# Window attention with a group norm and residual: output matrix and transposes on array quarters, values on column halves

### Which function is being tuned?

```python
v = group_norm(x, 32 groups)
Q, K, V = (einsum('bchw,oc->bohw', v, w) for w in (wq, wk, wv))   # 128 -> 64 channels
attn = softmax(Qw @ Kw.T * 64 ** -0.5)                           # per window, 49 x 49
ow = attn @ Vw                                                   # back to the image, 64 channels
y = einsum('bchw,oc->bohw', ow, wo)                              # 64 -> 128 channels
out = x + y * inv + (bn_beta - bn_mean * inv)                    # inv = bn_gamma / sqrt(bn_var + eps)
```

### What does the change do?

Five edits. The output matrix is computed in eight 64 x 64 products in place of four with 128 output channels. The transposes become 16 plain products of 49 x 49 with the identity, on quarters of the array, in place of four 128 x 128 transposes, and write the banks of the scores; they wait for the difference of the next octet, and the next scores wait for the copy of the probabilities. The values are computed on the two column halves of the array, in 48 products in place of 24. VectorE takes the difference right behind the maximum, ahead of the statistics. The bank tp_ps serves one small transpose at the start alone.

```diff
...
 
 
         qk_ps = ps("qk_ps", [P, 2, 512])
+
         sc_ps = ps("sc_ps", [P, 2, 512])
-        pt_ps = ps("pt_ps", [P, 512])
+        tp_ps = ps("tp_ps", [P, 512])
         v_ps = ps("v_ps", [P, 512])
         y_ps = [ps(f"y_ps{j}", [P, 512]) for j in range(2)]
...
                 if there(k + SCORE_LEAD, last):
                     maximum(g, k + SCORE_LEAD)
                     next(between, None)
+                if there(k + SCORE_LEAD, last):
+                    below_maximum(g, k + SCORE_LEAD)
+                    next(between, None)
                 if stat is not None:
                     take_stats(*stat[:3], stat[3])
-                    next(between, None)
-                if there(k + SCORE_LEAD, last):
-                    below_maximum(g, k + SCORE_LEAD)
                     next(between, None)
                 if stat is not None:
                     take_stats(*stat[:3], stat[4])
...
                 act.wait_ge(pt_done, OCTETS * g + n + 1)
                 if n >= 2:
                     act.wait_ge(o_done, OCTETS * g + n - 1)
-                nc.scalar.activation(pt[n % 2][:, :, :],
-                                     pt_ps[:, :].rearrange("p (b t) -> p b t", t=PAD)[:, :, 0:TOK],
+                nc.scalar.activation(pt[n % 2][:, :, :].rearrange("p (d c) t -> p c d t", c=2),
+                                     sc_ps[:, :, :].rearrange("p c (d t) -> p c d t", t=P)[:, :, :, 0:TOK],
                                      ACT.Copy).then_inc(pt_copied, 1)
 
             def copy_values(g, n):
...
                         last = nc.tensor.matmul(out, stat[s], move[m], start=i == 0, stop=i == 2)
                 return last
 
-            def transposes(g, n):
+            def transposes(g, n, end):
                 pe.wait_ge(norm_done, RING * g + n + 1)
-                if n > 0:
+
+                pe.wait_ge(sub_done, RING * g + min(n + SCORE_LEAD - TURN_LEAD + 1, end))
+                if n + SCORE_LEAD - TURN_LEAD >= end:
+
                     pe.wait_ge(pt_copied, RING * g + n)
+                pe.nop(nofuse=True)
                 for d in range(HALF):
-                    last = nc.tensor.transpose(pt_ps[:, d * P:(d + 1) * P],
-                                               pnorm[n % 2][:, 2 * d:2 * d + 2, :].rearrange("p a t -> p (a t)"),
-                                               id_sb[:, :])
+                    h, e = d // 2, d % 2
+                    for a in range(2):
+                        for c in range(2):
+                            rows = slice(PAD * c, PAD * c + TOK)
+                            last = nc.tensor.matmul(sc_ps[PAD * a:PAD * a + TOK, c, P * d:P * d + TOK],
+                                                    pnorm[n % 2][rows, 4 * h + 2 * e + a, 0:TOK], id_sb[rows, rows],
+                                                    start=True, stop=True)
                 last.then_inc(pt_done, 1)
 
             def project(g, n):
...
                 j, w = tile_of(n)
                 for b in range(PAIRS):
                     slot = w + 4 * (b % HALF) + 2 * (b // HALF)
-                    pair = [part[j][:, slot:slot + 2, :].rearrange("p w t -> p (w t)") for part in (xh, xl)]
-                    last = split_products([v_ps[:, b * MID:(b + 1) * MID]], [pair], [(w_hi[2][:, :], w_lo[2][:, :])])
+
+                    pair = [[part[j][:, slot + a, :] for part in (xh, xl)] for a in range(2)]
+                    last = split_products([v_ps[PAD * a:PAD * (a + 1), b * MID:(b + 1) * MID] for a in range(2)],
+                                          pair, [(w_hi[2][:, :], w_lo[2][:, :])] * 2)
                 last.then_inc(v_done, 1)
 
             def scores(g, n):
                 pe.wait_ge(qk_copied, RING * g + n + 1)
                 if n > 0:
                     pe.wait_ge(sub_done, RING * g + n)
+                if n > SCORE_LEAD - TURN_LEAD:
+
+                    pe.wait_ge(pt_copied, RING * g + n - (SCORE_LEAD - TURN_LEAD))
                 pe.nop(nofuse=True)
                 for b in range(HALF):
                     for c in range(2):
...
 
             def output(g, n):
                 pe.wait_ge(o_copied, RING * g + n + 1)
+                if n > 0:
+                    pe.wait_ge(y_added, 2 * (RING * g + n))
+                pe.nop(nofuse=True)
                 half = QCOL // 2
                 for c in range(2):
-                    for h in range(2):
-                        if c == 0 and n > 0:
-                            pe.wait_ge(y_added, 2 * (RING * g + n - 1) + h + 1)
-                        rows = slice(PAD * h, PAD * (h + 1))
-                        last = nc.tensor.matmul(y_ps[h][:, c * half:(c + 1) * half], woT[rows, :],
-                                                ot[n % 2][rows, c * half:(c + 1) * half], start=True, stop=True)
-                        if c == 1:
-                            last.then_inc(y_done, 1)
+                    for m in range(2):
+
+                        for h in range(2):
+                            rows, outs = slice(PAD * h, PAD * (h + 1)), slice(MID * m, MID * (m + 1))
+                            last = nc.tensor.matmul(y_ps[h][outs, c * half:(c + 1) * half], woT[rows, outs],
+                                                    ot[n % 2][rows, c * half:(c + 1) * half], start=True, stop=True)
+                            if c == 1 and m == 1:
+                                last.then_inc(y_done, 1)
 
             def step(g, k, end=RING + PROJECT_LEAD):
...
                 if there(k + OUTPUT_LEAD, end):
                     output(g, k + OUTPUT_LEAD)
                 if there(k + TURN_LEAD, end):
-                    transposes(g, k + TURN_LEAD)
+                    transposes(g, k + TURN_LEAD, end)
 
             pe.wait_ge(w_loaded, 16 * 10)
             for n, w_sb in enumerate((wq_sb, wk_sb, wv_sb)):
```

More of the change, by code:

```diff
@@ L500, in _ @@
             dve.wait_ge(tops_turned, 1)
-            link(nc.vector.tensor_reduce(top[:, :], pt_ps[0:3, 0:P], AX.X, ALU.max))
+            link(nc.vector.tensor_reduce(top[:, :], tp_ps[0:3, 0:P], AX.X, ALU.max))
             link(nc.vector.tensor_scalar(top[:, :], top[:, :], 1.0 / AMAX_RANGE, AMAX_RANGE, ALU.max, ALU.min))
@@ L789, in _ @@
             pe.wait_ge(tops_ready, 1)
-            nc.tensor.transpose(pt_ps[0:3, 0:P], tops[:, :], id_sb[:, :]).then_inc(tops_turned, 1)
+            nc.tensor.transpose(tp_ps[0:3, 0:P], tops[:, :], id_sb[:, :]).then_inc(tops_turned, 1)
             pe.wait_ge(powers_ready, 1)
```

### Where does the old version spend its time?

How to read it: one execution, slowest core, us unless ns; L and a number is a source line. 1 busy time by engine, 2 the same in 40 slices (tenths; PEclk the granted TensorE clock), 3 DMA queues, 4 the chain that set the end, 5 groups by cost and what they waited for, 6 DMA issues and landing times.

```text
span 2424.8 us, 139444 instructions
## 1 busy us (share of the span) xinstructions
PE 2290.8 (94%) x57351; PEld 1733.9 (72%) x57351; DVE 1974.4 (81%) x4342; ACT 1948.9 (80%) x3077; POOL 1660.7 (68%) x1546
## 2 busy tenths in 40 slices
PE   0499999999999999999999999999999999999998
PEld 0277777777777777777777777777777777777776
DVE  8878888888888888888887888888888888866666
ACT  0388878888788887888888888888878888888886
POOL 1377767677677776777766777667767677677775
PEclk9999999999999999999999999999999999999999
DMA  9667766677667776777766777667767777455552
GB/s 340 248 240 270 272 258 260 255 269 271 248 261 274 278 277 240 267 268 274 271 255 256 278 271 272 253 260 271 272 257 267 266 278 272 168 183 186 185 185 107
DMA packets 110779, 611.25 MB, mean 252 GB/s; under 512 B 13088, under 2 KB 13408, under 8 KB 110688
## 3 DMA queue, kind: packets, MB, share of 16 engines
q1 hardware_dynamic: 110688, 610.42, 67.3%
HBM read 404.85 MB, written 205.52 MB: 252 GB/s over the span
## 4 chain that ended last, share of the span: by engine, by line
PE 91%; issue 4%; DVE 2%; ACT 1%; POOL 1%; DMA 0%; ACTq 0%; DVEq 0%; SPq 0%; POOLq 0%
PE qk_ps L679 23%; PE y_ps L760 18%; PE v_ps L679 16%; PE pt_ps L687 12%; PE qk_ps L747 11%; PE sc_ps L729 10%; DVE moments L376 1%; ACT qk L597 0%; DVE stats L474 0%; POOL xl L279 0%; ACT pt L608 0%; DMA xs<-x_dram 0%; POOL xh L285 0%; ACT xn L588 0%; ACT ot L624 0%
## 5 line engine op out<-in xcount | busy, mean ns | idle before, releaser
L292 POOL TENSOR_TENSOR pnorm<-prob,rinv 128x392 f32<-128x392 f32 x512 | 432.2, 844 | 674.2 <-DVE rinv L416 674.2
L279 POOL TENSOR_TENSOR xl<-xn,xh 128x784 f16<-128x784 f32 x512 | 834.6, 1630 | 0.6
L427 DVE SCALAR_TENSOR_TENSOR os<-y_ps,bias,xs 128x392 f32<-128x392 f32 x1024 | 628.5, 614 | 19.3 <-PE y_ps L760 12.9
L365 DVE BATCH_NORM_STATS2 stats<-st 128x392 f32 (+1 forms) x992 | 543.5, 557 | 4.4 <-DMA st<-x_dram 4.3
L397 DVE TENSOR_REDUCE smax<-sc_ps 128x8 f32<-128x392 f32 x512 | 289.2, 565 | 314.8 <-PE sc_ps L729 301.1
L588 ACT ACTIVATE xn<-xs,gn 128x784 f32<-128x784 f32 x428 | 467.1, 1092 | 63.2 <-issue 63.2
L285 POOL CAST xh<-xn 128x784 f16<-128x784 f32 x512 | 438.4, 856 | 78.9 <-ACT xn L588 78.9
L624 ACT ACTIVATE ot<-qk_ps 128x392 f32<-128x392 f32 x512 | 270.7, 529 | 270.0 <-PE qk_ps L747 270.0
L760 PE MATMUL y_ps<-ot,woT 64*128 64x196 f32 x4096 | 483.5, 355 | 0.9 <-DVE os L427 0.9
L597 ACT ACTIVATE qk<-qk_ps 128x784 f32<-128x784 f32 x512 | 421.6, 823 | 77.1 <-PE qk_ps L679 24.3
L679 PEld LDWEIGHTS v_ps<-w_hi,xh 128*128 128x128 f16 x4096 | 358.0, 98 | 166.3 <-issue 166.3
(11 more groups left out here) (78 smaller groups left out, 3182.9 us busy)
## 6 DMA issues: line engine op xcount, KB each, us to landing
xs<-x_dram SPq DMA_DIRECT2D x256, 784.0 KB, 5.3
out_dram<-os SPq DMA_DIRECT2D x256, 784.0 KB, 3.7
st<-x_dram SPq DMA_DIRECT2D x248, 784.0 KB, 6.7
id_sb<-ident_dram SPq DMA_DIRECT2D x1, 64.0 KB, 4.2
wo_sb<-wo_dram SPq DMA_DIRECT2D x2, 32.0 KB, 3.6
wq_sb<-wq_dram SPq DMA_DIRECT2D x1, 32.0 KB, 5.5
wk_sb<-wk_dram SPq DMA_DIRECT2D x1, 32.0 KB, 5.1
wv_sb<-wv_dram SPq DMA_DIRECT2D x1, 32.0 KB, 4.7
```

The source lines that it names most:

```text
L279: nc.gpsimd.tensor_tensor(slots(xl[j], w), windows(xn[j], w), slots(xh[j], w), ALU.subtract).then_inc(xl_ready, 1)
L292: nc.gpsimd.tensor_tensor(pnorm[n % 2][:, :, 0:TOK], prob[n % 2][:, :, :], rinv[n % 2][:, :].unsqueeze(2).to_broadcast([P, PAIRS, TOK]), A ...
L365: ins = nc.vector.bn_stats(stats[:, strip, c, :], st[slot][:, c * QCOL:(c + 1) * QCOL])
L427: nc.vector.scalar_tensor_tensor(po, y_ps[h][:, 0:QCOL].rearrange("p (i c) -> p i c", i=WIN), bias[:, :], px, ALU.add, ALU.add).then_inc(y ...
```

### How fast was the old version?

| what | value |
|---|---|
| time, median of 3 runs (lowest to highest) | 2424.06 us (2421.43 to 2429.48) |
| profiled execution: its time; its span | 2426.58 us; 2424.8 us |
| TensorE matmul busy | 2290.8 us (94%) |
| VectorE busy | 1974.4 us (81%) |
| ScalarE busy | 1948.9 us (80%) |
| GpSimd busy | 1660.7 us (68%) |
| mean granted TensorE clock | 0.991 |
| TensorE's share of the chain that ended last | 91% |

### What happened to the run time?

Slower: a run takes 1.1% more time than it did.

The changed kernel takes 2449.76 us (2449.1 to 2454.37), the kernel before 2424.31 us in the same comparison. The ratio is 1.0107, with a 95% interval of 1.0085 to 1.0128: the change costs 1.1%.

The account below looks back on a forecast made before the run. The prediction took TensorE's step of about 4.47 us, repeated 512 times, to bound the kernel; three small terms together took 0.06 us off it, 31 us in all, giving 2393 us, range 2325 to 2455 us.

Parts of the forecast that it names:

- What bounds the kernel: TensorE, busy 94% of the span, sets the pace with a step of about 4.47 us per octet, 512 times.
- the hidden gain of the output matrix: Output work on quarters runs 0.1 to 0.2 us shorter per step, hidden by the transposes' wait for VectorE's subtraction.
- The three small terms: Project-to-values hand-over, values products and transposes in TensorE's step: together 0.06 us off each step.
- the hand-over from project to values: Between TensorE's last project pair and values, now on the same column halves: 0.09 us may go.
- the values themselves: TensorE's values group, 48 half-width products instead of 24: stays within 0.05 us of its 0.81 us either way.
- the transposes at most 0.08 shorter: TensorE's transposes as 32 records take 0.51 us instead of 0.59, possibly no gain once the drain is counted.
- The sum: Over all 512 steps of TensorE, 0.06 us off each gives 31 us, for a time of 2393 us.
- The rival for the slow side: Loads pace the values, 0.84 us; late subtraction; net 0.08 us a step, 41 us, 2465 us; slower by over 0.3%: 0.23.

### Why the gain of the step did not reach the time

**The main cause.** The transposes were moved into the banks of the scores, and so wait for VectorE's difference. That one wait takes back what the rest of the change gives. With the transposes alone put back (full width, own bank, no such wait) the kernel took 2344.8 us, 3.3% less than before the change; with the same transposes and the wait put ahead of them, 2439.6 us. So 94.8 us hang on the wait. In the two traces 54 us of them lie in the 17 undisturbed groups of 16 steps (67.5 us a group without the wait, 70.7 with it) and 37 in the 14 groups in which an image's statistics are closed or loops change. The changed kernel took 2449.8 us, against 2424.3 before; it lies 10 us above the run with the wait alone, mostly by its longer start (88.1 us for the first 16 steps, against 76.0).

**What bounds the kernel, and the hidden gain of the output matrix: right.** The forecast said that the output matrix on quarters would gain nothing, since maximum and difference, 1.1 us back to back, hold the transposes at 1.9 us behind the scores. Measured: 1.92 us, the transposes 0.09 us behind the end of the difference. With the output matrix alone put back, 16 steps took 70.79 us against 70.78 with the whole change. The size was right too: with the transposes at full width and no wait, the stretch from scores to transposes was 1.72 us against 1.86 before, 0.14 less, where the forecast had 0.1 to 0.2. Only 0.05 of it stands between output and transposes (0.82 us against 0.87); 0.12 stands between attended values and output (0.47 against 0.60), and the scores took 0.03 more.

**The three small terms: each as forecast, their net partly by luck.** The forecast took 0.06 us off the step: 0.09 for the hand-over from project to values, the values themselves within 0.05, the transposes at most 0.08 shorter, and nothing lost between scores and transposes. Measured from start to start of the groups, as medians over 400 to 1900 us:

| group, us | before | after |
|---|---|---|
| project | 1.14 | 1.05 |
| values | 0.80 | 0.85 |
| scores to transposes | 1.86 | 1.92 |
| transposes | 0.59 | 0.51 |
| step | 4.40 | 4.33 |

The three terms together took off 0.12 us (0.10 less, 0.05 more, 0.07 less), twice the 0.06. The stretch from scores to transposes, which the forecast kept at 1.9 us, gave back 0.06: it had been read in the one step of four that was longer (4.47 us, with 1.93 in this stretch), where the common step had 1.86. So the common step fell by 0.065 us because two errors cancelled. With the values alone put back the step is 4.38 us.

**The sum: this step failed.** It read "512 x 0.06 = 31 us", every step alike and nothing outside the steps. Neither held: the loop's turn, the start and the ends of images were put at nothing.

- *The turn of the loop.* TensorE's program loops every four steps, and the turn lies behind the transposes. Before, four long transposes whose operands were ready stood there, and no time is lost between transposes and project; the fourth step was 0.07 us longer, nearly all of it between its scores and its attended values (0.46 us in place of 0.40). Now TensorE is held at the wait, then has 32 short records, and then the turn: 0.33 us more in every fourth step, 4.66 against 4.33. In a group of 16 steps that is 1.33 us, and it eats the 0.065 us that each step gained: 70.78 us against 70.68. With the turn alone moved behind the long project group, in the same order of work, 16 steps took 69.45 us and the kernel 2418.0, which is 31.7 us less. So the cost belongs to where the loop turns and not to its number of instructions. The Trainium skill, Runtime: NRT & Kernel Launch, section "Instruction fetch mechanics", says that branching breaks the sequential fetch ahead. This case shows a cost at the branch, 0.33 us where the engine was held just before it and none where long work covers it, and does not show what the sequencer does in that time. It is no fetch by DMA: TensorE's queue for instructions (q8) moved no packet from 170 to 2400 us. Of the 0.33 us, 0.12 appear with the wait and four long transposes, the rest with 32 short records behind it; a run with the short records and no wait was not made.
- *The start.* The first 16 steps take 15.4 us more. TensorE runs through code there for the first time, it stops inside groups of products where the program has no wait, and these stops grow with the code. The kernels, by what of the change was put back or moved:

| kernel | packets of q8, 16 KB each: in all (until 180 us) | stops inside groups before 175 us | first 16 steps |
|---|---|---|---|
| before | 10 (9) | 1.4 us | 72.7 us |
| transposes put back, with the wait | 13 (12) | 4.3 us | 76.0 us |
| transposes put back, without it | 13 (12) | 4.3 us | 76.6 us |
| values put back | 14 (12) | 7.3 us | 84.4 us |
| output matrix put back | 15 (14) | 9.3 us | 84.9 us |
| turn moved | 22 (14) | 12.6 us | 84.0 us |
| all of the change | 16 (14) | 12.1 us | 88.1 us |

  In the 9.3 us are two distances of 0.48 us without idle time. The packets alone do not fix the stops (12 packets stand beside 4.3 and beside 7.3 us). That the cause is code that runs for the first time is shown inside one kernel: with the turn moved, four steps with the products of the loop's body are laid out once behind the loop. In the loop no group stops for over 0.45 us between 175 and 2372 us; in these four steps packets of q8 come again, two groups stop (0.70 us idle inside the attended values at 2382 us, 0.76 inside the values at 2390) and two steps take 5.3 us in place of 4.33. The same section of the Trainium skill, Runtime: NRT & Kernel Launch, says that crossing a block of instructions is mostly hidden; here single stops of 3.1 and 3.2 us are not. The granted clock of 100 to 175 us was 0.86 instead of 0.95, so some of the products there also ran at the level of 1.2 GHz. By the kernel with the turn moved, no more than some 3 us of the 15.4 hang on it: the clock was 0.95 there, and the first 16 steps still took 14.6 us more than 16 later ones, against 17.3 in the changed kernel and 2.0 before.
- *The ends of images.* The 14 groups that are not undisturbed take 9.5 us more together. When an image's statistics are closed, VectorE runs an instruction of 3.58 us between maximum and difference. TensorE's matmuls stand 3.7 us at the transposes for it, its weight loads 4.0. The transposes before did not wait for the difference. With the wait put ahead of full-width transposes these groups cost 6.7 us more than before the change, so most of it is the wait again.

**The rival for the slow side: its outcome, not its mechanism.** The forecast named as the strongest way to a slower time that weight loads would pace the 48 values products at 17.5 ns each, 0.84 us in place of 0.72, and gave 2465 us for it. The pairs of values started every 0.03 us, as the full-width ones before, and the group took 0.85 us with its hand-over, 0.05 more than before and not 0.12.

So the time came out slower because of costs beside the common step: 26.6 us in all from the first maximum to the last, of which 15.4 at the start, 9.5 at the ends of images and 1.7 in the rest.

### What carries over to other kernels?

A gain for one step counts only after the step with the loop's turn, the first pass through the code and the irregular steps are looked at too; the profile's mean hides them, the distances between the starts of one instruction that occurs once a step show them. To share a bank is to take over its readers as a wait: price that wait by what it adds in every kind of step (here 0.17 us in the common one, 4.38 against 4.21, and 0.27 in the one with the loop's turn, 4.50 against 4.23), and put a loop's turn behind long work that waits for nothing. More and smaller products on parts of the array were cheap here in the steady state and dear in the first pass.

### What did the runs show of the hardware?

- 48 half-width float16 products of 64 columns ran in pairs every 0.03 us, at the pace of 24 full-width ones; going from project (column halves) to full-width values cost 0.09 us more than to values on halves.
- 32 records of 49 columns in float32 took 0.43 to 0.47 us on quarters. The attended values took 0.61 us where a group of another shape of the array followed and 0.47 where quarters followed.
- The turn of TensorE's loop took no time between the groups behind work that was ready (before, the fourth step was 0.07 us longer, behind its scores), 0.12 us behind a wait and four products of 128 columns, and 0.33 us behind a wait and 32 records of 49.
- Four steps of the same products ran without a stop over 0.45 us inside a group as a loop, with no packet on the instruction queue, and with stops of up to 0.95 us from start to start and steps of 5.3 us in place of 4.33 when laid out once. At the start single stops reached 3.2 us.
- A releaser named by the profile can be a coincidence that repeats: the low part of the input on GpSimd was named 83 times, with at most 0.3 us each, and no longer when only the turn of the loop moved.
